# One core's head-pair loop of a gated linear attention: one emission in place of three, and the next chunk's preparation moved behind the state update

### What is the reference?

```python
q = _l2norm((h @ Wq).reshape(B, T, 16, 64)); k = _l2norm((h @ Wk).reshape(B, T, 16, 64))
v = (h @ Wv).reshape(B, T, 16, 64)
alpha = jax.nn.sigmoid(h @ Wg).reshape(B, T, 16, 64)
def step(S, inp):
    a_t, k_t, v_t, q_t = inp
    S = a_t[..., None] * S + k_t[..., None] * v_t[..., None, :]
    o_t = jnp.einsum('bhkv,bhk->bhv', S, q_t)
    return (S, o_t)
return o @ Wo
```

### What was edited?

The three VectorE operations of `gla_prep` become one emission, placed behind both of its matmuls, with one set of waits ahead and one semaphore increment behind. The preparation of chunk cc+1 and the transposes of chunk cc+2 are now emitted behind chunk cc's state update, and the copy of the output comes after them. So the transposes and copies of chunk cc+2, which use the same buffers as chunk cc, now stand behind the matmuls that read chunk cc's. The operations themselves, their shapes and their number are the same.

```diff
-                        bld.emit("v", lambda e, g=g: e.tensor_tensor(
-                            SC[:, g["vbd"]:g["vbd"] + 128], g["scb"][:, 256:384], CN["bdm"][:, :], ALU.mult),
-                            reads=[slc, rCN], writes=[rvbd])
                         bld.emit("t", lambda e, hp=hp, cc=cc, g=g: e.matmul(
                             g["scb"][:, 0:C],
...
-                        bld.emit("v", lambda e, g=g: e.tensor_tensor(
-                            SC[:, g["scm"]:g["scm"] + C], g["scb"][:, 0:C],
...
-                        bld.emit("v", lambda e, hp=hp, cc=cc, base=base, g=g: e.tensor_scalar(
-                            SC[:, g["smm"]:g["smm"] + C],
...
+                        bld.emit("v", [
+                            lambda e, g=g: e.tensor_tensor(
+                                SC[:, g["vbd"]:g["vbd"] + 128], g["scb"][:, 256:384],
+                                CN["bdm"][:, :], ALU.mult),
+                            lambda e, g=g: e.tensor_tensor(
+                                SC[:, g["scm"]:g["scm"] + C], g["scb"][:, 0:C],
+                                CN["maskT2"][:, :], ALU.mult),
+                            lambda e, hp=hp, cc=cc, base=base, g=g: e.tensor_scalar(
+                                SC[:, g["smm"]:g["smm"] + C],
+                                YT[:, A_QH + hp * 256 + cc * C:A_QH + hp * 256 + (cc + 1) * C],
+                                SF[:, base + 20 + cc:base + 21 + cc], None, ALU.mult),
+                        ], reads=[slc, rCN, rqh, rcol], writes=[rvbd, rscm, rqg])
...
                     for cc in range(NC_T):
-                        if cc + 2 < NC_T:
-                            trs[cc + 2] = gla_tr(cc + 2)
-                        if cc + 1 < NC_T:
-                            pregs[cc + 1] = gla_prep(cc + 1, trs[cc + 1])
                         g = GP[cc % 2]
...
-                        bld.emit("s", lambda e, hp=hp, cc=cc, g=g, poc0=poc0: e.copy(
-                            YT[:, A_O + hp * 256 + cc * C:A_O + hp * 256 + (cc + 1) * C],
-                            g["pob"][:, poc0:poc0 + C]),
-                            reads=[slo], writes=[ro])
...
                             reads=[rput, rcol, rST], writes=[rST])
+                        if cc + 2 < NC_T:
+                            trs[cc + 2] = gla_tr(cc + 2)
+                        if cc + 1 < NC_T:
+                            pregs[cc + 1] = gla_prep(cc + 1, trs[cc + 1])
+                        bld.emit("s", lambda e, hp=hp, cc=cc, g=g, poc0=poc0: e.copy(
+                            YT[:, A_O + hp * 256 + cc * C:A_O + hp * 256 + (cc + 1) * C],
+                            g["pob"][:, poc0:poc0 + C]),
+                            reads=[slo], writes=[ro])
```

More of the change, by code:

```diff
@@ L576, in gla_prep @@
                             reads=[rvts, rCN], writes=[slc])
-                        rvbd = reg(rSC, g["vbdn"])
-                        bld.emit("v", lambda e, g=g: e.tensor_tensor(
-                            SC[:, g["vbd"]:g["vbd"] + 128], g["scb"][:, 256:384], CN["bdm"][:, :], ALU.mult),
-                            reads=[slc, rCN], writes=[rvbd])
                         bld.emit("t", lambda e, hp=hp, cc=cc, g=g: e.matmul(
@@ L586, in gla_prep @@
                             reads=[rkbd, rqh], writes=[slc])
+                        rvbd = reg(rSC, g["vbdn"])
                         rscm = reg(rSC, g["scmn"])
-                        bld.emit("v", lambda e, g=g: e.tensor_tensor(
-                            SC[:, g["scm"]:g["scm"] + C], g["scb"][:, 0:C],
-                            CN["maskT2"][:, :], ALU.mult),
-                            reads=[slc, rCN], writes=[rscm])
                         rqg = reg(rSC, g["smmn"])
-                        bld.emit("v", lambda e, hp=hp, cc=cc, base=base, g=g: e.tensor_scalar(
-                            SC[:, g["smm"]:g["smm"] + C],
-                            YT[:, A_QH + hp * 256 + cc * C:A_QH + hp * 256 + (cc + 1) * C],
-                            SF[:, base + 20 + cc:base + 21 + cc], None, ALU.mult),
-                            reads=[rqh, rcol], writes=[rqg])
+                        bld.emit("v", [
[10 more added lines that the diff above has]
+                        ], reads=[slc, rCN, rqh, rcol], writes=[rvbd, rscm, rqg])
                         return (rkts, rvts, rvbd, rscm, rqg)
```

### What did one profiled run look like?

One profiled execution on the slowest core, in us unless ns is written; L12 is line 12 of the kernel. 1 busy time (PEld: TensorE's weight loads), 2 busy tenths in 40 slices (PEclk: granted clock), 3 DMA queues, 4 the chain that ended last, 5 costly groups with the idle time before them and its releaser, 6 DMA issues.

```text
span 6926.6 us, 81025 instructions; the slowest of 8 cores (6839.7 to 6926.6 us)
## 1 busy us (share of the span) xinstructions
PE 3623.4 (52%) x23312; PEld 2234.6 (32%) x23312; DVE 2623.9 (38%) x7910; ACT 1284.8 (19%) x4201; POOL 549.0 (8%) x1020
## 2 busy tenths in 40 slices
PE   3554467555354445655535544665544455376553
PEld 1332245322132224532223322453222233255321
DVE  2444412344444441234443344123454344411445
ACT  2222210101222221011022222111102222211110
POOL 2000100000100011000010001000002000100000
PEclk8655579855666668975566565897556666599755
DMA  4000060044400006003340001501334000230223
GB/s 72 4 1 1 12 98 1 8 66 74 93 4 1 1 7 104 1 15 69 70 88 4 1 1 22 89 1 35 63 67 77 4 1 1 43 68 1 49 49 73
DMA packets 113413, 248.97 MB, mean 36 GB/s; under 512 B 11824, under 2 KB 11856, under 8 KB 112992
## 3 DMA queue, kind: packets, MB, share of 16 engines
q0 software_dynamic: 89952, 193.46, 16.7%
q1 hardware_dynamic: 23040, 50.34, 3.4%
HBM read 386.63 MB, written 16.78 MB: 58 GB/s over the span
## 4 chain that ended last, share of the span: by engine, by line
PE 40%; DVE 22%; DMA 14%; issue 12%; ACT 9%; POOL 2%; DVEq 1%; SPq 1%; another core or an unknown queue 0%; ACTq 0%; POOLq 0%
DMA SCb<-WA 5%; DMA WA<-f 4%; PE PA L375 3%; PE PB L375 3%; DVE STATE L638 2%; DMA WA<-w 2%; DVE SCb L578 2%; PE PDB L964 2%; PE PC L940 2%; PE PA L940 2%; DVE SFf L633 2%; PE PA L730 1%; PE PG L964 1%; PE PC L759 1%; PE PB L730 1%
## 5 line engine op out<-in xcount | busy, mean ns | idle before, releaser
L375 PE MATMUL PB<-YT,WA 128*128 128x256 bf16 x2048 | 333.9, 318 | 289.1 <-DVE SFf L453 225.0
L375 PE MATMUL PA<-YT,WA 128*128 128x256 bf16 x2048 | 346.9, 327 | 255.9 <-DVE SFf L453 104.2
L375 PEld LDWEIGHTS PB<-YT,WA 128*128 128x128 bf16 x2048 | 218.5, 112 | 389.2 <-issue 339.4
L375 PEld LDWEIGHTS PA<-YT,WA 128*128 128x128 bf16 x2048 | 219.2, 113 | 363.9 <-issue 313.1
L638 DVE SCALAR_TENSOR_TENSOR STATE<-STATE,SFf 64x64 bf16<-64x64 bf16 x1024 | 287.9, 281 | 63.7 <-DVE SFf L633 3.6
L749 DVE TENSOR_TENSOR YT<-YT,PDB 128x256 bf16<-128x256 bf16 x96 | 40.5, 422 | 707.6 <-PE PDB L744 707.6
L971 DVE CAST WA<-PDB 64x512 bf16<-64x512 f32 x256 | 174.9, 683 | 323.9 <-PE PDB L964 321.7
L442 POOL TENSOR_TENSOR YT<-YT,SCb 128x256 bf16<-128x256 bf16 x256 | 165.6, 667 | 1590.4 <-ACT SCb L517 1162.9
L261 POOL DMA_DIRECT2D WA<-f x128 | 68.4, 583 | 2444.5 <-DVE SCb L895 1432.5
L407 DVE TENSOR_SCALAR rows<-PS 16x256 f32<-16x256 f32 x32 | 11.9, 407 | 540.5 <-PE PS L398 540.5
L964 PE MATMUL PDB<-WA,SCb 64*64 64x512 bf16 x256 | 160.5, 627 | 102.8 <-DMA WA<-f 93.7
(11 more groups left out here) (237 smaller groups left out, 8286.8 us busy)
## 6 DMA issues: line engine op xcount, KB each, us to landing
WA<-w POOLq DMA_DIRECT2D x64, 684.0 KB, 36.8
WA<-f POOLq DMA_DIRECT2D x128, 256.0 KB, 9.2
WA<-f POOLq DMA_DIRECT2D x16, 2048.0 KB, 22.6
SCb<-WA SPq DMA_DIRECT2D x256, 128.0 KB
WA<-w POOLq DMA_DIRECT2D x84, 256.0 KB, 51.1
XS<-x POOLq DMA_DIRECT2D x32, 512.0 KB, 9.4
y<-SFf SPq DMA_DIRECT2D x32, 512.0 KB
WA<-Wq POOLq DMA_DIRECT2D x32, 256.0 KB, 12.0
```

The costliest lines, as they stand in the source:

```text
L375: bld.emit("t", [lambda e, kc=kc, mc=mc, wn=wn, pt_=pt_, c0=c0: e.matmul(pt_[:, c0:c0 + 256], wsl(wn, kc, mc * 128, 128), YT[:, A_H + kc * ...
```

### What were the times without the change?

| | |
|---|---|
| time, median of 2 runs | 6930.23 us (6922.88 to 6937.58) |
| profiled execution, its own time | 6928.13 us |
| its span, slowest core | 6926.6 us |
| TensorE matmul (PE) busy | 3623.4 us, 52% |
| TensorE weight load (PEld) busy | 2234.6 us, 32% |
| VectorE (DVE) busy | 2623.9 us, 38% |
| ScalarE (ACT) busy | 1284.8 us, 19% |
| GpSimd (POOL) busy | 549.0 us, 8% |
| stretch 165 to 240 us (head pairs of one tile): PE, DVE, ACT busy | 33.96, 45.61, 19.16 of 75 us |
| the same stretch: granted TensorE clock | 0.50 of full speed |

### What was expected?

The prediction took the head-pair loop to be bound by latency between TensorE and VectorE. Three chunks of 2.41 us plus 2.73 made 9.96 us per pair against 9.77, 24 us over 128 pairs: 6955 us, range 6890 to 7050.

### Faster or slower?

Run time went up by 1.0%.

The kernel after takes 6994.17 us (median of 14 runs, 6979.3 to 7068.13), the kernel before 6924.94 us (median of 13): a ratio of 1.0101, with a 95% interval of 1.0074 to 1.0128. That is 1% slower, about 70 us, inside the range given and in the direction of the sum, but nearly three times the 24 us that the sum came to. One execution of after, the 7068.13 us one, was in a slower state in which the cores of one die are granted a lower clock, and the ratio leaves it out.

What follows compares the result with a forecast made beforehand.

Steps and rivals of the forecast that it cites:

- the sum: Head-pair loop: three times 2.41 plus 2.73 is 9.96 us per pair, 0.19 more than 9.77; times 128, 24 us.
- The loop is bound by latency; no engine is full: Head-pair loop, 1251 of 6930 us: one chain between TensorE and VectorE sets the time, and no engine is full.
- The round trip saved and the lost lead nearly cancel: Head-pair loop: saving VectorE's 0.47 us wait for scores nearly offsets preparation no longer running a chunk ahead; 24 us slower.
- from a pair's last chunk to the next pair's first: Step between head pairs, output matmul to output matmul: 1.83 + 0.13 + 0.57 + 0.20, put at 2.73 us.
- the second preparing matmul behind the first: Preparation at the step between pairs: the second matmul, ahead of v's masking, adds 0.13 us, an estimate.
- the way back to TensorE: End of each chunk's chain, from VectorE's preparation back to TensorE: 0.20 us, an estimate; 0.26 seen behind the state update.
- the chunks in mid pair: Three steps per pair, output matmul to output matmul: 1.61 + 0.03 + 0.57 + 0.20, put at 2.41 us each.
- The terms of VectorE: Chunk chain from its output matmul: PUT starts at 0.64, state updated at 1.61, three overlapping preparing operations take 0.57 us.
- the number of steps from pair to pair: Head-pair loop: each of 128 pairs counted as three mid-pair chunks plus one step to the next pair.
- the old period: Head-pair loop before the change: a pair takes 8.94 + 0.83 = 9.77 us, 128 pairs 1251 us.
- The case named for a slower end, 7115 us: Preparing operations don't overlap (0.75), ways back cost 0.26, waits add 0.10: 2.75 and 2.97 us, 11.2 per pair.

### Why was the prediction right, and where its size was off?

**The main cause.** The change does two things that work against each other in the head-pair loop. It puts VectorE's three preparing operations behind both of their matmuls in one emission, which takes a round trip between VectorE and TensorE away; and it moves the preparation of the next chunk behind the state update, which takes its lead away. Each was measured alone. With the merge alone, in the old order, the kernel took 6776.03 us, 0.9753 of before. With the new order alone it took 7249.87 us, 1.0455 of before. Together they came to 6994.17 us, 1.0101 of before. In the sum of the head-pair loops, from a tile's first `PUT` to its last, the merge alone takes 1203 us down to 1033, and the new order on top of it brings 1276: 170 us gained and 242 lost, 72 us more than before, which is the measured 70. With the preparation put back ahead of the output matmuls and nothing else, the kernel took 6835.14 us and the loops 1099 us, so the preparation's place is the larger part of what the order costs (10.34 - 8.95 = 1.39 us per pair of heads, 176 us), measured with the transposes already late.

**"The loop is bound by latency; no engine is full": right.** VectorE does the same 7910 instructions in 2581.5 us of busy time, 42 us less than before, and the kernel is slower. What grew is the wait of the state's `PUT` for TensorE, from 112.5 to 423 us, since it now comes in every chunk.

**"The round trip saved and the lost lead nearly cancel": right, with the remainder too small.** The prediction had 9.77 us per pair before and 9.96 after, 24 us in all. The means over the trace are 9.86 and 10.34, and the sum of the loops grew by 72 us. Three terms of the sum were too small.

**The first mis-sized term: from a pair's last chunk to the next pair's first.** It was put at 2.73 us and measured 2.91, 20 us over the 112 times that it occurs. The prediction gave 0.13 us, an estimate, for the second preparing matmul behind the first. In the trace of the kernel after it started 0.42 behind it (187.46 to 187.88), with 0.31 of idle ahead of its weight load. Before, the second matmul had to wait for VectorE's masking, which hid this. In the program that matmul waits for TensorE's own semaphore, because it writes the same PSUM tile as the first; that this wait makes the difference between 0.13 and 0.42 is read from the instruction and the gap, and no run took it away. So v's masking began 2.20 us behind the output matmul (186.00 to 188.20) and not 1.96; the way back to TensorE, from the end of the scaling of q to the output matmul, gave 0.06 of that back (0.14 for 0.20).

**The second: the chunks in mid pair.** They were put at 2.41 us each and measured 2.37, 2.50 and 2.55, 0.19 us more per pair and 24 us in all. The terms of VectorE held: `PUT` 0.65 behind the output matmul, state update ended at 1.60, and 0.57 for the three operations (185.18 to 185.75). The way back to TensorE was taken as 0.20 in all chunks; it was 0.14 in chunks 0 and 1 and 0.24 in chunks 2 and 3. The cause lies in a line of the diff that the sum had left out, the copy of the output that moved to the end of the chunk: the output matmuls of chunks 2 and 3 then wait for ScalarE's semaphore too. With that copy alone put back ahead of `PUT`, the kernel took 6980.79 us, the gap was 0.14 everywhere and a pair took 10.11 us in place of 10.34, 30 us in the sum of the loops.

**The third: the number of steps from pair to pair.** The sum takes whole pairs times 128. The step from a pair's last chunk to the next pair's first is the one place in which the new loop is shorter than the old (3.66 us before, put at 2.73), and the last pair of each of the 16 tiles has no such step. So 16 x 0.93 = 15 us of the forecast gain aren't there.

The three make 59 us (20 + 24 + 15). Against that the old period was 0.09 too low, since 9.77 was one pair and 9.86 the mean, 11 us over 128 pairs. That leaves 48 us, which is what lies between the 24 that were forecast and the 72 of the loops.

**The case named for a slower end, 7115 us, didn't come.** It needed the three operations not to overlap. They overlapped (0.29, 0.21 and 0.23 us of work in 0.57). The Trainium skill, in "VectorE: DVE Perf Modes", section "Two Vector instructions with no wait between them", says that a VectorE instruction is held until the earlier ones have finished when it starts in another group of 32 partitions than the one before it. By that rule the trace agrees: the three operations all start at partition 0 and overlap, while the two halves of the state update, at partitions 0 and 64, start 0.29 us apart with 0.28 of work each.

### What carries over to other kernels?

In a loop of small operations that two engines hand to and fro, write down the cycle from one output matmul to the next and count what stands in it: merging emissions pays where it takes a round trip out (here 1.41 us of 9.86 per pair in the old order and 1.92 of 12.26 in the new), and work for the next step belongs in the time in which an engine waits anyway, ahead of the operation that closes the loop. If a reordering is needed for one thing, move that alone: with the transposes behind the matmuls that read their buffers, as in the change, and the preparation left ahead, the kernel took 6835.14 us against 6994.17. The merge in the old order was faster still, 6776.03 us, but there the state update of a pair's first two chunks reads k and v of its last two, which had been copied over theirs, so that time is no goal: before a lead is kept, look at what it writes over. Where an emission moves, look at which waits the others gain by it.

### What did the runs show of the hardware that wasn't expected?

- A second semaphore wait that had long been met still cost TensorE 0.10 us ahead of a weight load (0.24 against 0.14 from the end of the VectorE operation in the rows shown; as means of the trace 0.26 against 0.15), and in a loop bound by latency that is time: 0.23 us per pair. The Trainium skill, in "Perfetto Trace Analysis", section "Identifying Dependency Chains", says that instructions which wait on several engines may get extra semaphore instructions in front. This case's trace agrees: between the end of the scaling of q and the output's first weight load it has two semaphore instructions on TensorE in every chunk 2 and 3 of the kernel after and one in every chunk 0 and 1; with the output's copy put back, it has one in all 512 chunks.
- Two dependent writes of TensorE into one PSUM tile, 0.26 and 0.21 us of work, started 0.42 us apart at a granted clock of 0.50, with 0.31 of idle between their weight loads and about 0.15 between the matmuls; where TensorE's matmuls don't wait for one another, as the output's two, they started 0.03 apart.
